# Reordering transposes, gates and small vector steps in a chunked delta-rule attention kernel

**Profile.** The page is one execution under the profiler, slowest core; times in us unless marked ns, Lnnn a source line. Parts: engine busy times, 40 slices in busy tenths (PEclk is TensorE's granted clock), DMA queues, the critical chain, the costliest instruction groups (busy, mean ns, idle before and its releaser), DMA issues.

```text
span 2374.5 us, 79866 instructions
## 1 busy us (share of the span) xinstructions
PE 2278.0 (96%) x23662; PEld 1854.9 (78%) x23662; DVE 2056.1 (87%) x5358; ACT 1832.1 (77%) x6426; POOL 1698.6 (72%) x4565
## 2 busy tenths in 40 slices
PE   6799999999999999999999999999999999999996
PEld 5687887878788787877878788787878878787885
DVE  5788888988889888888888888888988889888898
ACT  3678888778877787887878788788787877778872
POOL 0777777777777777777777777777777777777774
PEclk9999999999999999999999999999999999999998
DMA  3221222222222222222222222221212222122121
GB/s 144 47 57 38 46 57 43 59 43 55 43 42 59 43 55 47 40 54 47 54 48 51 46 44 51 51 52 46 57 38 50 52 46 56 42 54 44 42 60 38
DMA packets 406908, 120.91 MB, mean 51 GB/s; under 512 B 307096, under 2 KB 384744, under 8 KB 406632
## 3 DMA queue, kind: packets, MB, share of 16 engines
q1 hardware_dynamic: 402280, 103.76, 19.7%
q10 hardware_dynamic: 4608, 16.91, 2.3%
HBM read 71.35 MB, written 44.90 MB: 49 GB/s over the span
## 4 chain that ended last, share of the span: by engine, by line
PE 76%; ACT 5%; DMA 5%; SPq 5%; DVE 4%; issue 4%; POOL 1%; DVEq 0%; POOLq 0%; ACTq 0%
PE bank L366 16%; PE bank L372 16%; PE bank L466 8%; PE bank L378 8%; PE bank L538 7%; PE bank L509 4%; SPq L298 3%; ACT ys L614 3%; PE bank L391 3%; PE bank L523 2%; PE bank L494 2%; DMA from_lanes<-tl 2%; PE bank L425 2%; DMA tu<-from_lanes 2%; PE bank L530 2%
## 5 line engine op out<-in xcount | busy, mean ns | idle before, releaser
L1033 POOL TENSOR_TENSOR tl<-tl,prod 32x14 f32<-32x14 f32 (+6 forms) x1820 | 548.0, 301 | 142.6
L1029 POOL TENSOR_TENSOR prod<-lanes,tl 32x14 f32<-32x14 f32 (+6 forms) x1820 | 483.0, 265 | 132.5
L372 PE MATMUL bank<-xw,wh 128*128 (+1 forms) x2096 | 524.5, 392 | 19.5 <-issue 9.8
L372 PEld LDWEIGHTS bank<-xw,wh 128*128 128x128 f32 x2096 | 387.4, 190 | 91.4 <-issue 14.5
L807 DVE SCALAR_TENSOR_TENSOR cv<-bank,wh,cv 128x256 f32<-128x256 f32 x786 | 354.6, 480 | 72.5 <-ACT cv L609 58.6
L807 DVE SCALAR_TENSOR_TENSOR ckq<-bank,wh,ckq 128x256 f32<-128x256 f32 x786 | 344.2, 479 | 23.1 <-ACT ckq L609 8.9
L609 ACT ACTIVATE ckq<-bank,wh 128x256 f32<-128x256 f32 x262 | 124.3, 474 | 232.7 <-PE bank L372 232.7
L1016 POOL TENSOR_TENSOR tl<-lanes,cst 32x256 f32<-32x256 f32 x130 | 109.2, 840 | 267.7 <-DMA lanes<-m_rows 267.7
L466 PE MATMUL bank<-xw,wh 128*128 (+1 forms) x1048 | 260.9, 390 | 0.0
L538 PE MATMUL bank<-wo,og 128*128 128x256 f32 x1032 | 245.8, 381 | 7.9 <-DVE os L860 7.0
L378 PE MATMUL bank<-state,kq 128*128 128x256 f32 x896 | 243.3, 394 | 0.0
(11 more groups left out here) (138 smaller groups left out, 5474.5 us busy)
## 6 DMA issues: line engine op xcount, KB each, us to landing
gr<-g_rows SPq DMA_DIRECT2D x132, 256.0 KB, 3.2
m_rows<-mp SPq DMA_DIRECT2D x130, 256.0 KB
mp<-cst SPq DMA_DIRECT2D x1040, 4.0 KB, 1.8
tu<-from_lanes SPq DMA_DIRECT2D x1032, 8.0 KB, 1.7
wh<-wall ACTq DMA_DIRECT2D x16, 776.0 KB, 4.4
from_lanes<-tl SPq DMA_DIRECT2D x258, 32.0 KB
lanes<-m_rows SPq DMA_DIRECT2D x130, 32.0 KB, 1.9
wo<-wout ACTq DMA_DIRECT2D x16, 256.0 KB, 2.7
```

The costliest lines, as they stand in the source:

```text
L372: last = nc.tensor.matmul(bank(g, NB, WIN), w[:, n, k, :], xw[:, cx, k, :, :], start=k == 0, stop=k == KT - 1)
L1029: nc.gpsimd.tensor_tensor(part, bc(lanes[:, j, j + 1:], 2, j), bc(tl[:, 0, j, 0:j], 1, n), ALU.mult).then_inc(g_step, 1)
L1033: nc.gpsimd.tensor_tensor(tl[:, 0, j + 1:, 0:j], tl[:, 0, j + 1:, 0:j], part, ALU.subtract).then_inc(g_step, 1)
```

**Old kernel.**

| what | value |
|---|---|
| measured time, median of 3 | 2380.03 us (2378.62 to 2381.19) |
| profiled execution, its own time | 2376.43 us |
| its span | 2374.5 us |
| granted clock of TensorE, mean | 0.992 |
| TensorE busy | 2278.0 us (96%) |
| VectorE busy | 2056.1 us (87%) |
| ScalarE busy | 1832.1 us (77%) |
| GpSimd busy | 1698.6 us (72%) |
| chain that ended last | TensorE 76%, ScalarE 5%, DMA 5%, SyncE 5%, VectorE 4% |

**Task.**

```python
mixed = silu(causal_conv4(x @ Wqkv.T))            # q, k, v
beta = sigmoid(x @ Wb.T);  g = -exp(A_log) * softplus(x @ Wa.T + dt_bias)
# for every token, per value head; q and k are l2-normalised, q is scaled by 1/sqrt(128)
state = state * exp(g)
delta = (v - state.T @ k) * beta
state = state + outer(k, delta)
o     = state.T @ q
# then
y = rmsnorm(o) * norm_w * silu(x @ Wz.T)
x = layernorm(x + y @ Wout.T)
x = layernorm(x + x @ (W * scale).T + bias)
```

**Patch.** On TensorE the key and query transposes (`p_qkt`) go ahead of the attention product (`p_py`), and the value transposes (`p_vt`) ahead of the second square section (`p_sq`). On ScalarE the tanh of k and q and the copy of `uf` go ahead of the first tap of the second value tile, and the sums of squares of k and q ahead of the copies of `nn`. On VectorE the convolution taps are put in another order with the gate of k and q among them; the gate of the output comes after a tap; the gate of v comes behind the addition to `os`; `tq` comes ahead of the new state; `var` comes behind `wk`; and the addition to `acc` comes behind `mp`. No operation is added or removed.

```diff
@@ -484,10 +484,6 @@
                     quarters(5, 0, p_n, (lambda u, h: mp[h, r2, u, 0, h], lambda u, h: tu[h, e2, 0, u]),
                              (lambda u, h: tu[h, e2, 0, u], lambda u, h: mp[h, r2, u, 0, h]))
 
-                if do3:
-                    pe.wait_ge(a_y, m3 + 1)
-                    units(14, p_py, lambda u: mp[:, r3, u, 1, :], lambda u: ys[:, u])
-
                 pe.wait_ge(d_cv0, m1 + 1)
                 pe.wait_ge(d_kq, m1 + 1)
                 for n in range(2 * NB):
@@ -495,6 +491,10 @@
                 last.then_inc(p_qkt, 1)
 
                 if do3:
+                    pe.wait_ge(a_y, m3 + 1)
+                    units(14, p_py, lambda u: mp[:, r3, u, 1, :], lambda u: ys[:, u])
+
+                if do3:
                     unless_last(pe, loop, r, lambda: units(15, p_up, lambda u: kd[:, r3, u], lambda u: ys[:, u]))
 
                 if do3:
@@ -509,12 +509,6 @@
                     last = nc.tensor.matmul(bank(20, NB, 2 * P)[:, b], kq[:, r1, b, 0, :],
                                             kq[:, r1, b].rearrange("p n i -> p (n i)"), start=True, stop=True)
                 last.then_inc(p_kk, 1)
-
-                if do2:
-                    pe.wait_ge(in_x, 16)
-                    pe.wait_ge(a_n, m2 + 1)
-                    quarters(0, 5, p_sq, (lambda u, h: nn[h, 0, u], lambda u, h: tu[h, e2, 1, u]),
-                             (lambda u, h: nn[h, 1, u], lambda u, h: nn[h, 0, u]))
 
                 pe.wait_ge(d_v, m1 + 1)
                 if not steady:
@@ -522,6 +516,12 @@
                 for u in range(U):
                     last = nc.tensor.transpose(bank(19, U, P)[:, u], vch[:, u // NV, u % NV, :], ident)
                 last.then_inc(p_vt, 1)
+
+                if do2:
+                    pe.wait_ge(in_x, 16)
+                    pe.wait_ge(a_n, m2 + 1)
+                    quarters(0, 5, p_sq, (lambda u, h: nn[h, 0, u], lambda u, h: tu[h, e2, 1, u]),
+                             (lambda u, h: nn[h, 1, u], lambda u, h: nn[h, 0, u]))
 
             def to_channels(m):
 
@@ -642,6 +642,14 @@
                         last = nc.scalar.activation(wx[low, NV * n:NV * (n + 1)], by_unit(ps[6][h, 0:NV * HB]), ACT.Copy, scale=-1.0)
                     last.then_inc(a_w, 1)
                 tap0(2, cv[:, :, 0, :], 9, p_v0, d_v)
+                act.wait_ge(d_cvk, m1 + 1)
+                act.wait_ge(d_cvq, m1 + 1)
+                nc.scalar.activation(kq[:, r1], ckq[:], ACT.Tanh, scale=0.5).then_inc(a_thkq, 1)
+                if do3:
+                    act.wait_ge(p_xo, m3 + 1)
+                    for n, h in enumerate((top, low)):
+                        last = nc.scalar.activation(uf[top, NV * n:NV * (n + 1), HB:P], by_unit(ps[6][h, HB * U:HB * (U + NV)]), ACT.Copy)
+                    last.then_inc(a_xo, 1)
                 tap0(3, cv[:, :, 1, :], 10, p_v1, d_v)
                 if do3:
                     def q_scaled():
@@ -652,13 +660,6 @@
                                                  scale=si[:, r3, 2, u:u + 1]).then_inc(a_o1, 1)
 
                     unless_first(act, loop, r, q_scaled)
-                    act.wait_ge(p_xo, m3 + 1)
-                    for n, h in enumerate((top, low)):
-                        last = nc.scalar.activation(uf[top, NV * n:NV * (n + 1), HB:P], by_unit(ps[6][h, HB * U:HB * (U + NV)]), ACT.Copy)
-                    last.then_inc(a_xo, 1)
-                act.wait_ge(d_cvk, m1 + 1)
-                act.wait_ge(d_cvq, m1 + 1)
-                nc.scalar.activation(kq[:, r1], ckq[:], ACT.Tanh, scale=0.5).then_inc(a_thkq, 1)
                 if do3:
                     act.wait_ge(d_og, m3 + 1)
                 act.wait_ge(p_z, m1 + 1)
@@ -674,17 +675,17 @@
                     with act.If(loop[1] > 0):
                         act.dma_start(wh[:], wall[loop[0] + 1]).then_inc(in_w, 16)
 
+                act.wait_ge(p_qkt, m1 + 1)
+                wait(act, d_tq, m1)
+                for n in range(2 * NB):
+                    nc.scalar.activation(junk[:, n], bank(17, 4, P)[:, n], ACT.Square,
+                                         accum_out=ss[:, n:n + 1]).then_inc(a_ss, 1)
                 if do2:
                     act.wait_ge(p_n, m2 + 1)
                     nc.scalar.activation(nn[:, 0].rearrange("p u c -> p (u c)"), bank(5, 1, HB * U)[:, 0], ACT.Copy, scale=-1.0)
                     nc.scalar.activation(nn[top, 1].rearrange("p u c -> p (u c)"), part(0, low, 0, 1), ACT.Copy, scale=-1.0)
                     nc.scalar.activation(nn[low, 1].rearrange("p u c -> p (u c)"), part(0, top, 0, 1), ACT.Copy,
                                          scale=-1.0).then_inc(a_n, 1)
-                act.wait_ge(p_qkt, m1 + 1)
-                wait(act, d_tq, m1)
-                for n in range(2 * NB):
-                    nc.scalar.activation(junk[:, n], bank(17, 4, P)[:, n], ACT.Square,
-                                         accum_out=ss[:, n:n + 1]).then_inc(a_ss, 1)
                 if do3:
 
                     act.wait_ge(d_o, m3 + 1)
@@ -825,9 +826,12 @@
                     for h, o in ((slice(0, HB), slice(HB, P)), (slice(HB, P), slice(0, HB))):
                         last = nc.vector.tensor_tensor(vn[h, 1], tu[h, r3 % 2, 2], bank(5, U, HB)[o], ALU.add)
                     last.then_inc(d_vn, 1)
-                conv((0, 1), (0, 2), (1, 1))
                 nc.vector.tensor_tensor(si[:, r1], sc[:, m1], sc[:, m1], ALU.max).then_inc(d_si, 1)
-                conv((1, 2), (0, 3), (1, 3))
+                conv((0, 1), (0, 2), (1, 1), (1, 2))
+                if do3:
+                    nc.vector.scalar_tensor_tensor(by_batch(eq[:]), bc(tq[:, r3, NB:2 * NB], 2, NV), 4 * RMS_EPS * 4 * P,
+                                                   by_batch(si[:, r3, 6, :]), ALU.mult, ALU.mult).then_inc(d_eq, 1)
+                conv((1, 3), (0, 3))
                 if do3:
                     def against_state():
                         dve.wait_ge(a_vt, U * (m3 + 1))
@@ -843,16 +847,13 @@
                     unless_first(dve, loop, r, against_state)
                     if r == 0:
                         only(dve, loop[1] < 1, value_alone)
+                conv((2, 1),)
+                if do3:
                     gate(m3, (r + RING - 1) % RING)
-                conv((2, 1), (3, 1), (2, 2))
-                if do3:
-                    nc.vector.scalar_tensor_tensor(by_batch(eq[:]), bc(tq[:, r3, NB:2 * NB], 2, NV), 4 * RMS_EPS * 4 * P,
-                                                   by_batch(si[:, r3, 6, :]), ALU.mult, ALU.mult).then_inc(d_eq, 1)
-                conv((2, 3), (3, 2), (3, 3))
+                conv((2, 2),)
+                silu2(flat(kq[:, r1]), flat(ckq[:]), a_thkq, d_kq)
+                conv((3, 1), (3, 2), (2, 3), (3, 3))
                 silu2(zs[:, r1], bank(12, U, P), a_thz, d_z)
-                silu2(flat(kq[:, r1]), flat(ckq[:]), a_thkq, d_kq)
-                wait(dve, p_vt, m1)
-                silu2(flat(vch[:]), flat(cv[:]), a_thv, d_v)
                 if do3:
                     def add_state_part():
                         dve.wait_ge(p_py, m3 + 1)
@@ -873,36 +874,37 @@
 
                     if r == 0:
                         only(dve, loop[1] < 1, attention_alone)
-                    unless_last(dve, loop, r, new_state)
-
+                wait(dve, p_vt, m1)
+                silu2(flat(vch[:]), flat(cv[:]), a_thv, d_v)
                 dve.wait_ge(a_ss, 4 * (m1 + 1))
                 nc.vector.scalar_tensor_tensor(tq[:, r1], ss[:], 0.25, eps[:], ALU.mult, ALU.add).then_inc(d_tq, 1)
+                if do3:
+                    unless_last(dve, loop, r, new_state)
                 dve.wait_ge(d_tq, m1 + 1)
                 nc.vector.reciprocal(rec[:], tq[:, r1]).then_inc(d_rec, 1)
                 dve.wait_ge(d_rec, m1 + 1)
                 dve.wait_ge(d_si, m1 + 1)
                 nc.vector.scalar_tensor_tensor(by_batch(bp[:]), bc(rec[:, 0:NB], 2, NV), 0.25, by_batch(si[:, r1, 1, :]),
                                                ALU.mult, ALU.mult).then_inc(d_bp, 1)
+                dve.wait_ge(d_bp, m1 + 1)
+                nc.vector.tensor_tensor(wk[:], bp[:], si[:, r1, 3, :], ALU.mult).then_inc(d_wk, 1)
                 if do3:
                     dve.wait_ge(d_eq, m3 + 1)
                     dve.wait_ge(a_sso, 4 * (m3 + 1))
                     nc.vector.scalar_tensor_tensor(var[:], sso[:], 4.0 / P, eq[:], ALU.mult, ALU.add).then_inc(d_var, 1)
-                dve.wait_ge(d_bp, m1 + 1)
-                nc.vector.tensor_tensor(wk[:], bp[:], si[:, r1, 3, :], ALU.mult).then_inc(d_wk, 1)
                 dve.wait_ge(d_wk, m1 + 1)
                 dve.wait_ge(p_qkt, m1 + 1)
                 nc.vector.tensor_tensor(
                     kd[:, r1].rearrange("p (b v) d -> p b v d", b=NB), bc(bank(17, 4, P)[:, 0:NB], 2, NV),
                     bc(by_batch(wk[:]), 3, P), ALU.mult).then_inc(d_kd, 1)
-                if do3:
```

(4 more changed lines are left out.)

**Forecast.** TensorE was taken to bound the kernel, but only just, with the blocks' loop almost equal. About 3 us from 112 steady passes and 4 us from 16 head starts made 7 us: 2373 us, range 2351 to 2393.

**After the run.** The kernel now needs 2.6% more time.

The changed kernel takes 2442.46 us (median of five runs, 2441.47 to 2444.68) against 2380.03 us: ratio 1.0265, 95% interval 1.025 to 1.0279. It is slower by 62.4 us, or 0.49 us in each of 128 passes; the prediction had 7 us faster. The profiled span is 2442.8 us at a granted clock of 0.993, so the clock (0.992 before) has no part in it.

The account below looks back on a forecast made before the run.

Parts of the forecast that it names:

- Two loops: TensorE's own sequence and the loop from mp through stores and loads of blocks back to L366, called almost equal.
- Durations: VectorE instructions at a new place were to take as long as before, a cost put at nothing.
- The transposes in the time of the ys copy: On TensorE, key transposes, 0.47 us of loads, fill the time in which ys is copied; about 0.13 us a pass won.
- The projection behind the addition to os: Output projection waits for VectorE's 0.68 us addition to read its bank; start 1237.36 against 1237.26, a loss of 0.1 us.
- Head starts: At 16 head starts TensorE waits 14.0 us in all for the blocks; a quarter microsecond each won, 4 us.
- The sum: 0.03 us a pass over 112 steady passes, about 3 us, plus 4 us at head starts: together 7 us.
- The way to the other side: Variance behind new state, GpSimd stops longer, blocks 0.15 us later in 128 passes; with projection stop about 2399 us; slower 0.29.

**Why the prediction was wrong.**

The main cause of the 62.4 us: the change put a tiny VectorE copy of scalars (`si`, 128x28) straight behind the additions `vn`, where GpSimd's 1.27 us mask addition runs, and the copy waits for that addition: 949 ns on average in place of 181. By this delay `eq`, a product of 128x4 elements five VectorE instructions later, comes under GpSimd's next long operation and waits too: 450 ns in place of 172. With the copy back behind three taps and all else changed, the kernel took 2378.71 us, the time of the kernel before. With the copy left in its place and the GpSimd addition cut into four, it took 2377.26 us. The stall needs the rest of the change to cost time: in the old kernel the copy in that place, at 1050 ns, left the time at 2379.81 us.

**Two loops.** The prediction said that two loops are almost equal, TensorE's own sequence and that of the blocks through memory, and summed what each would gain. This is the step that failed, together with a cost that it put at nothing: an instruction of VectorE at another place was to take as long as before. There is a third loop: attention product, addition to `os`, `mp`, `vn`, the copy and the taps of k, second value projection, and back to the attention product by way of the projection for the output gate. In the old order it had slack: a stall of 0.87 us per pass in it cost nothing. In the changed order the two stalls together no longer fit. In a pass in the middle of the run the copy takes 1.18 us and `eq` 0.60 us, TensorE waits 0.41 us for the last tap of k, and the pass takes 18.22 us, against 17.53 us for the mean pass before.

The loss lies mostly in passes with both stalls. In the changed kernel 80 of 121 passes have both and take 18.21 us on average. With the gate of v alone put back ahead of the addition to `os`, 61 passes in which only the copy waited took 17.50 us, and 61 in which `eq` waited as well 18.14 us; the kernel took 1.0164 of the old time. With k's last tap alone put back ahead of q's, 0.4 us earlier, it took 1.019. How the slack divides among the moved parts, the later attention product with them, and what moving `eq` alone would give, was not measured; nor is it explained why the 25 passes of the changed kernel with neither stall still take 17.76 us. The gate of v cannot simply be counted with its 0.68 us: from the addition to `os` to the start of `vn` VectorE needs 5.87 us before and 5.96 us after, as before the change it stood 0.55 us there for TensorE.

**Durations.** The prediction charged VectorE nothing for moved instructions. For instructions with a PSUM operand that holds: the taps of k and q take 477 ns on average after and 479 before. For the two above, with both operands in SBUF, it depends on what GpSimd does at that moment.

**The transposes in the time of the ys copy.** It expected about 0.13 us a pass from the transposes of k and q filling the time in which TensorE's weight loads stop for the copy of `ys`. That stop, 25.5 us in 128 times before, is gone from the list of waits; in one pass the transposes' loads end at 1215.99 us and the attention product's begin at 1215.96 us. The mechanism held; its size was not measured apart.

**The projection behind the addition to os.** It expected to lose 0.1 us a pass there. With the copy put back, the loads of the projection wait 29.1 us in 80 passes, against 10.8 us in 16 before, and TensorE itself 14.0 us against 7.0, at the last pass of each head, which the prediction left out. Direction right.

**Head starts.** It expected 4 us from TensorE's 14.0 us of waits for the solved blocks. With the copy put back 3.4 us of them are left, 10.6 us less; too small a term, and the 7 us more at the projection eats most of it.

**The sum.** With the copy put back, and so without the stalls, the rest of the change measures 0.9996 of the old time (0.9986 to 1.0005), at most some 3 us faster. The 7 us would have been missed as well. The sum was also at odds with itself: its new start of the projection, 0.1 us later than the old, already had the 0.13 us of the transposes taken off, so that TensorE's sequence came out longer, by about 11 us in 112 passes, and the 7 us do not hold this.

**The way to the other side.** It named a later variance on GpSimd, together with the stop at the projection, and 2399 us; 0.15 us in 128 passes give 19 us alone, so the stop is not in that figure. GpSimd does wait more for the variance, 150.4 us against 15.1, but with the copy put back it still waits 90.8 us and the kernel is as fast as before, so a wait of that size lies off the path.

**What to carry to other kernels.**

When a reordering moves VectorE instructions that read two SBUF operands, look up what GpSimd runs at the new place: here a 0.18 us instruction took nearly as long as the 1.27 us GpSimd instruction beside it. This stall was not idle time and had no releaser in the profile; look for one and the same small shape with a longer mean, ending when a GpSimd instruction ends. And before summing gains, follow every loop from one pass to the next, also those with slack: here a stall of 111 us in all was free in one order and, with less slack and a second stall behind it, part of a 62 us loss in another.

**What the runs showed of the hardware.**

VectorE's copy of 128x28 took 0.18 us beside no long GpSimd instruction, 1.18 us when it started 0.13 us behind the start of a GpSimd addition of 1.27 us, and 0.31 us on average when that addition was four of 0.45 us. In two passes of the changed kernel the copy started with the addition or 0.04 us ahead of it, and took 0.19 us. Taps of 128x256 with one operand in PSUM took 0.48 us beside the same addition. Cutting that one GpSimd instruction into four, at 55.3 us more of GpSimd's busy time, made the whole kernel 65 us faster.

GpSimd is held up in its turn. In the changed kernel the gate of k and q on VectorE, with both operands in SBUF, starts 0.01 us ahead of a GpSimd addition of 32x50, and that addition takes 0.81 us; another of the same shape in the same pass takes 0.28 us:

```profile
1213.02 0.68 DVE L815 SCALAR_TENSOR_TENSOR kq<-kq,ckq 128x512 f32<-128x512 f32 x1
1213.03 0.81 POOL L1035 TENSOR_TENSOR tl<-tl,prod 32x50 f32<-32x50 f32 x1
...
1217.12 0.28 POOL L1035 TENSOR_TENSOR tl<-tl,prod 32x50 f32<-32x50 f32 x1
```
